# Scores contracted over 98 rows, unit scales and residual sums moved inside the chunks, three weight loads issued elsewhere

**Trace summary.** How to read it: one execution, slowest core, us unless ns; L and a number is a source line. 1 busy time by engine, 2 the same in 40 slices (tenths; PEclk the granted TensorE clock), 3 DMA queues, 4 the chain that set the end, 5 groups by cost and what they waited for, 6 DMA issues and landing times.

```text
span 1162.6 us, 16775 instructions
## 1 busy us (share of the span) xinstructions
PE 1057.1 (91%) x5552; PEld 495.6 (43%) x5552; DVE 959.5 (83%) x1995; ACT 448.9 (39%) x742; POOL 572.3 (49%) x571
## 2 busy tenths in 40 slices
PE   4837879898899879899999999999999999999997
PEld 3322424334344333444444444444444444444443
DVE  7656998888889675699998998998988989989963
ACT  3244445555556534233333333333333333333321
POOL 5142638677686554345435444444354354454442
PEclk8887979999999979999999999999999999999998
DMA  6935445666766773333334334323333333343341
GB/s 181 297 120 126 129 139 120 184 166 147 196 149 163 187 178 96 87 88 77 82 88 94 71 79 95 86 71 86 88 79 77 88 86 70 87 95 71 79 87 43
DMA packets 227669, 131.66 MB, mean 113 GB/s; under 512 B 178845, under 2 KB 193961, under 8 KB 227370
## 3 DMA queue, kind: packets, MB, share of 16 engines
q1 hardware_dynamic: 224048, 124.56, 43.2%
q10 hardware_dynamic: 3578, 6.56, 1.8%
HBM read 57.42 MB, written 19.66 MB: 66 GB/s over the span
## 4 chain that ended last, share of the span: by engine, by line
PE 68%; DVE 17%; DMA 6%; POOL 4%; issue 3%; ACT 2%; SPq 1%; ACTq 0%; DVEq 0%; POOLq 0%
PE bank L1541 39%; PE bank L1558 19%; DVE nm L968 3%; PE bank L588 3%; DVE xc L955 2%; PE bank L646 2%; PE bank L674 2%; POOL ohl L418 2%; PE bank L658 1%; DMA qs<-nl 1%; POOL ql L414 1%; DVE w_unit L1035 1%; PE bank L567 1%; DMA xc<-in_x_dram 1%; DVE st L934 1%
## 5 line engine op out<-in xcount | busy, mean ns | idle before, releaser
L1541 PE MATMUL bank<-gate_up,qf 128*128 128x512 f16 (+1 forms) x2304 | 465.0, 363 | 6.6 <-DVE xr L978 4.0
L1541 PEld LDWEIGHTS bank<-gate_up,qf 128*128 128x128 f16 x2304 | 226.2, 98 | 243.9 <-issue 7.2
L1558 PE MATMUL bank<-down_w,h_across 128*128 128x512 f16 x1056 | 235.8, 382 | 5.0 <-DMA h_across<-h_parts 5.0
L1491 POOL TENSOR_TENSOR h<-h,hsn 128x512 f32<-128x512 f32 (+1 forms) x96 | 93.2, 985 | 153.9 <-DVE hsn L1688 153.9
L1558 PEld LDWEIGHTS bank<-down_w,h_across 128*128 128x128 f16 x1056 | 103.9, 98 | 128.6 <-issue 9.1
L1606 ACT ACTIVATE bank<-h 128x512 f32<-128x512 f32 (+1 forms) x96 | 54.3, 566 | 237.1 <-DVE h L1662 237.1
L1499 POOL TENSOR_TENSOR h_parts<-h,h_parts 128x512 f16<-128x512 f32 (+1 forms) x96 | 101.8, 1074 | 0.0
L1643 DVE TENSOR_TENSOR h<-sg,bank 128x512 f32<-128x512 f32 (+1 forms) x96 | 61.1, 636 | 42.2 <-ACT sg L1589 42.1
L1597 ACT CAST h_parts<-h 128x512 f16<-128x512 f32 (+1 forms) x96 | 55.9, 583 | 102.5 <-POOL h L1491 102.5
L968 DVE TENSOR_REDUCE nm<-bank 128x4 f32<-128x512 f32 x128 | 81.2, 679 | 13.1 <-PE bank L605 13.1
L1333 POOL TENSOR_TENSOR xc<-xc,xs 128x512 f32<-128x512 f32 x32 | 33.9, 1058 | 114.6 <-DVE xc L1328 114.6
(11 more groups left out here) (183 smaller groups left out, 1664.7 us busy)
## 6 DMA issues: line engine op xcount, KB each, us to landing
qs<-qh SPq DMA_DIRECT2D x64, 128.0 KB
xr<-in_x_dram SPq DMA_DIRECT2D x8, 1024.0 KB, 5.4
x_after_attention<-xr SPq DMA_DIRECT2D x32, 256.0 KB, 2.9
xc<-x_after_attention SPq DMA_DIRECT2D x32, 256.0 KB, 2.9
yr<-x_after_attention SPq DMA_DIRECT2D x32, 256.0 KB, 3.0
out_dram<-yr SPq DMA_DIRECT2D x32, 256.0 KB, 2.0
xc<-in_x_dram SPq DMA_DIRECT2D x7, 1024.0 KB, 6.2
qs<-ql SPq DMA_DIRECT2D x32, 128.0 KB
```

The costliest lines, as they stand in the source:

```text
L1491: g.tensor_tensor(blocks(hb[p][:, a:b]), blocks(hb[p][:, a:b]), per_block(hsn[:, a // BLK:b // BLK], WIDE[c] // BLK), ALU.mult).then_inc(s ...
L1541: m = mm(bank[GU_BANKS[c][half]][:, 0:WIDE[c]], xt[:, a, :], w[:, kt, col:col + WIDE[c]], start=n == 0, stop=n == 3 * KT - 1)
L1558: m = mm(bank[7][:], across(ft, h), w[:, ft, :], start=ft == 0 and n == 0, stop=ft == FT - 1 and n == 2)
```

**Old kernel.**

| what | value |
|---|---|
| time, median of 3 runs | 1166.37 us (1166.16 to 1171.83) |
| time of the profiled execution | 1164.44 us |
| its span | 1162.6 us |
| PE, PEld | 1057.1 us (91%), 495.6 us (43%) |
| DVE | 959.5 us (83%) |
| ACT | 448.9 us (39%) |
| POOL | 572.3 us (49%) |
| 60 to 80 us: PE, DVE busy, granted clock | 11.18 us, 17.18 us, 0.90 |
| 80 to 100 us: PE, DVE busy, granted clock | 8.72 us, 3.09 us, 0.58 |
| 100 to 130 us: PE, DVE busy, granted clock | 25.65 us, 28.15 us, 0.94 |
| chain that ended last, by engine | PE 68%, DVE 17%, DMA 6%, POOL 4% |

**Reference program.**

```python
def _L0_xattn_ref(q, k, v, Wq, bq, Wk, bk, Wv, bv, Wo, bo):      # 16 heads of 32
    qh, kh, vh = heads(q @ Wq + bq), heads(k @ Wk + bk), heads(v @ Wv + bv)
    scores = jnp.einsum('bhqd,bhkd->bhqk', qh, kh) * scale
    attn = jax.nn.softmax(scores, axis=-1)
    out = jnp.einsum('bhqk,bhkd->bhqd', attn, vh)
    return concat(out) @ Wo + bo

def _L0_ffn_ref(x, w_gate, w_up, w_down):                        # 512 -> 1408 -> 512
    # each linear quantises x and w in blocks of 16: max|.|/6 is a block's scale,
    # values are rounded to the grid 0, 0.5, 1, 1.5, 2, 3, 4, 6 and scaled back
    h = silu(fp4_linear(x, w_gate)) * fp4_linear(x, w_up)
    return fp4_linear(h, w_down)

x = x + jnp.tanh(g_xattn[0]) * _L0_xattn_ref(_layernorm(x), ctx_512, ctx_512, ...)
x = x + jnp.tanh(g_ffn[0]) * _L0_ffn_ref(_layernorm(x), w_gate, w_up, w_down)
```

**Change tried.** Six things are changed. (1) The two score products contract over 98 rows instead of 128, and the clearing of rows 98 to 127 of `ks` and both `qs` buffers on POOL is gone, with the semaphore `qs_clear`. (2) The SP queue issues the load of the raw down weights (`dn_raw`), with its wait for the second reduction of the gate weights, in chunk 0 behind the two DMAs of the maxima rows instead of before chunk 0; the next chunk's query stack stands behind it. (3) The ACT queue issues the loads of the raw gate and up weights before the query weights are split, behind a wait for the first x chunk, and no longer after the first transposed x is copied. (4) DVE computes the block scales of the next chunk's units (`unit_scales`) after the second of four head groups instead of after the fourth. (5) POOL adds the residual's bias tiles (`residual`) two after the first two `unit_low`, one after `rd_low` and one after the last `unit_low`, instead of all four at the start of the chunk. (6) In the last chunk the residual stays whole.

```diff
--- before.py
+++ after.py
@@ -159,7 +159,7 @@
         cout = fac[:, 7:8]
         ph.close()
 
-        names = ("const_step qs_clear x_half ld_wq ld_wo ld_b ld_g ld_s ld_o ld_k ld_v ident_ok const_ok tanh_ok ctx_ps ctx_t_ok "
+        names = ("const_step x_half ld_wq ld_wo ld_b ld_g ld_s ld_o ld_k ld_v ident_ok const_ok tanh_ok ctx_ps ctx_t_ok "
                  "bcol_ok k_ps "
                  "kf_ok v_ps mx_ok mx_t md_ok mx_b mx_rd chain_setup fac_ok wsplit_h wsplit_l k_h k_l ks_dma vs_ok bo_ok "
                  "st_ok ln_a ve_ok rstd_ok shift_ok xn_ok xt_ps xt_hi xt_lo q_ps qf_ok qh_ok ql_ok m_ps m_red "
@@ -176,6 +176,7 @@
         w_st = [sem(f"w_st{n}") for n in range(6)]
 
         last = NCH - 1
+        ROWS = 3 * DK + 2
         STACK = 16 * (3 * G + 1)
 
         def xchunk(rows, row):
@@ -322,7 +323,9 @@
                     sp.dma_start(qs[p][3 * DK:3 * DK + 1, :, :], nh[:, :]).then_inc(s["nm_dma"], 16)
                     sp.dma_start(qs[p][3 * DK + 1:3 * DK + 2, :, :], nl[:, :]).then_inc(s["nm_dma"], 16)
                     if i == 0:
-                        sp.wait_ge(s["qs_clear"], 1)
+                        sp.wait_ge(s["wred_g"], 2)
+                        sp.wait_ge(s["wsplit_l"], 3)
+                        sp.dma_start(dn_raw, w_down.rearrange("(t p) n -> p t n", p=P)).then_inc(ld_raw[2], 16)
                     if i < last:
                         stack_q(i + 1)
                     if i == last:
@@ -346,8 +349,6 @@
                 sp.wait_ge(s["k_l"], 1)
                 stack_k(2, kl)
                 stack_q(0)
-                sp.wait_ge(s["wred_g"], 2)
-                sp.dma_start(dn_raw, w_down.rearrange("(t p) n -> p t n", p=P)).then_inc(ld_raw[2], 16)
                 for i in range(NCH):
                     body(i)
 
@@ -381,9 +382,8 @@
                 link(g.memset(half, -0.5))
                 link(g.memset(ones, 1.0))
                 link(g.memset(zero, 0.0))
-                link(g.memset(ks[3 * DK:P, :, :, :].bitcast(f32), 0.0))
-
-                link(g.memset(ks[3 * DK:3 * DK + 2, :, :, :], MAXROW))
+                g.memset(ks[3 * DK:ROWS, :, :, :], MAXROW).then_inc(s["const_ok"], 1)
+                pool.wait_ge(s["const_ok"], 1)
 
                 def norm_stats(i):
 
@@ -392,8 +392,6 @@
                     pool.wait_ge(s["rstd_ok"], i + 1)
                     g.tensor_tensor(shift, negmean, rstd, ALU.mult).then_inc(s["shift_ok"], 1)
 
-                g.memset(qs[0][3 * DK:P, :, :].bitcast(f32), 0.0).then_inc(s["const_ok"], 1)
-                pool.wait_ge(s["const_ok"], 1)
                 g.memset(sumw[:], 0.0)
                 link(g.memset(spread[:], 0.0))
                 for hg in range(HG):
@@ -421,9 +419,9 @@
                     pool.wait_ge(s["rdh_ok"], i + 1)
                     g.tensor_tensor(rdl[:], rd[:], rdh[:], ALU.subtract).then_inc(s["rdl_ok"], 1)
 
-                def residual(i):
+                def residual(i, t0=0, t1=TC):
                     pool.wait_ge(s["xr_in"], 16 * (i + 1))
-                    for t in range(TC):
+                    for t in range(t0, t1):
                         g.tensor_tensor(xr[:, t, :], xr[:, t, :], bo_b[:], ALU.add).then_inc(s["xr_ok"], 1)
 
                 def unit_scaled(w):
@@ -447,13 +445,14 @@
                     here = units[i]
                     if i == 1:
                         pool.wait_ge(s["bo_ok"], 1)
-                    if i >= 1:
+                    if i == last:
                         residual(i - 1)
-                    if i == last:
                         tiles.rstd(pool, 0, 0)
                     if i < last:
                         for w in before[0:2]:
                             unit_low(w)
+                        if i >= 1:
+                            residual(i - 1, 0, 2)
                         pool.wait_ge(qs_dma[i % 2], STACK * (i // 2 + 1))
                         q_low(i + 1, 0)
                     for w in (before[2:4] if i < last else before[0:3]):
@@ -461,9 +460,13 @@
                     if i >= 1:
                         rd_low(i - 1)
                     if i < last:
+                        if i >= 1:
+                            residual(i - 1, 2, 3)
                         q_low(i + 1, 1)
                         for w in before[4:]:
                             unit_low(w)
+                        if i >= 1:
+                            residual(i - 1, 3, 4)
                     else:
                         for w in before[3:]:
                             unit_low(w)
@@ -480,9 +483,6 @@
                     if i == 0:
                         pool.wait_ge(s["wsplit_h"], 4)
                         g.tensor_tensor(wol[:], wo_raw, woh[:], ALU.subtract).then_inc(s["wsplit_l"], 1)
-                        pool.wait_ge(s["wsplit_l"], 3)
-                        g.memset(qs[1][3 * DK:P, :, :].bitcast(f32), 0.0).then_inc(s["qs_clear"], 1)
-                        pool.wait_ge(s["qs_clear"], 1)
                     if i < last:
                         if here:
                             pool.wait_ge(s["wn_ok"], i)
@@ -602,8 +602,8 @@
                         pe.wait_ge(s["exp_ok"], H * i - 4 + n + 1)
                     for g in range(G):
                         h = hg * G + g
-                        m = mm(bank[2 + n % 4][:, g * LKV:(g + 1) * LKV], qs[p][:, h, t * P:(t + 1) * P],
-                               ks[:, h, p, :], start=g == 0, stop=True, skip_group_check=True)
+                        m = mm(bank[2 + n % 4][:, g * LKV:(g + 1) * LKV], qs[p][0:ROWS, h, t * P:(t + 1) * P],
+                               ks[0:ROWS, h, p, :], start=g == 0, stop=True, skip_group_check=True)
                     m.then_inc(s["m_ps"], 1)
 
                 def max_transposed(i):
@@ -655,7 +655,7 @@
                         n = hg * G + g
                         if n >= 4:
                             pe.wait_ge(s["exp_ok"], H * i + n - 3)
-                        mm(bank[2 + n % 4][:], ks[:, n, p, :], qs[p][:, n, :], start=True, stop=True
+                        mm(bank[2 + n % 4][:], ks[0:ROWS, n, p, :], qs[p][0:ROWS, n, :], start=True, stop=True
                            ).then_inc(s["s_ps"], 1)
 
                 def attend(i, hg):
@@ -782,15 +782,16 @@
                 c.then_inc(s["kf_ok"], 1)
                 act.wait_ge(s["kf_ok"], 1)
                 a.copy(kh, kf).then_inc(s["k_h"], 1)
+                act.wait_ge(x_in, 16)
                 act.dma_start(bv_b[0:1, :], bv.rearrange("(o n) -> o n", o=1)).then_inc(s["ld_s"], 16)
                 act.dma_start(wv_raw, wv.rearrange("(t p) n -> p t n", p=P)).then_inc(s["ld_v"], 16)
                 act.dma_start(bo_b[:], bo.rearrange("(o n) -> o n", o=1).to_broadcast([P, D])).then_inc(s["ld_o"], 16)
+                act.dma_start(gu_raw[:, 0, :, :], w_gate.rearrange("(t p) n -> p t n", p=P)).then_inc(ld_raw[0], 16)
+                act.dma_start(gu_raw[:, 1, :, :], w_up.rearrange("(t p) n -> p t n", p=P)).then_inc(ld_raw[1], 16)
                 act.wait_ge(s["fac_ok"], 2)
                 for c in wq_halves:
                     a.activation(wqh[:, :, c], wq_raw[:, :, c], ACT.Copy, scale=cwq).then_inc(s["wsplit_h"], 1)
                 x_high(0)
-                act.dma_start(gu_raw[:, 0, :, :], w_gate.rearrange("(t p) n -> p t n", p=P)).then_inc(ld_raw[0], 16)
-                act.dma_start(gu_raw[:, 1, :, :], w_up.rearrange("(t p) n -> p t n", p=P)).then_inc(ld_raw[1], 16)
                 act.wait_ge(s["ld_g"], 32)
                 a.activation(tg, gates[:, 0:1], ACT.Tanh)
                 a.activation(ffn_gate_t, gates[:, 1:2], ACT.Tanh).then_inc(s["tanh_ok"], 1)
@@ -1118,6 +1119,8 @@
                                 moments(i + 2)
                             if hg == 1:
                                 stats(i + 2)
+                                if i >= 1:
+                                    unit_scales(i + 1)
                             if hg == 2:
                                 normalise(i + 2)
                     if i == 0:
@@ -1125,8 +1128,6 @@
                     if i == 1:
                         down_maxima(3)
                         down_maximum()
-                    if 1 <= i < last - 1:
-                        unit_scales(i + 1)
 
                 def powers(a, b):
 
```

**Effect.** The changed kernel takes 1133.61 us (median of 4 runs, 1132.31 to 1139.12) against 1166.26 us of the kernel before (4 runs, 1163.07 to 1171.83).

A forecast was written before the change was run, and what follows sets the result against it. The prediction took chunk 0 to be bound by one DMA, the low maxima row behind the down weights. It summed 14 + 1.5 + 2 + 2.5 = 20 us off 1166.4 us to 1147 us, range 1135 to 1157.

The forecast's parts named there:

- The maxima row behind the down weights: Chunk 0: both maxima rows issued ahead of the down weights' load should land near 77 us, 14 us less.
- The next query stack: Beside the first chunk's attention, behind the moved load: not needed until about 100 us, so no new wait expected.
- 2 us of slow-clock work behind that stall: Chunk 0, behind the low row's stall: part of the work at granted clock 0.58 should come back, 2 us.
- The unit scales and residual sums at the borders: Five chunk borders: moving scales (4.36 us, into 1.43 us idle DVE time) and sums gains 0.5 us each, 2.5 us in all.
- The gate and up loads: Before the first score product: earlier loads free the queue for the first query stack; the 1.78 us pause mostly goes, 1.5 us.
- The shorter contraction: Score products over 98 rows: the number of streamed columns stays as it is, so nothing gained.

**Why the prediction was wrong: the right sign, and a cost at the chunk borders taken for the work's own.**

The kernel became 32 us faster; 19 were forecast, with a range that ended 1.4 us above the result. The outcome has two main causes of about equal size.

The first is the wait for the maxima row. With the down weights' load alone moved behind the maxima rows, the kernel took 1151.8 us, a ratio of 0.9849 (0.9817 to 0.9881), or 17.6 us off 1166.

The second is a collision at the chunk borders. GpSimd's residual sums ran beside VectorE's unit scales and normalisation and stretched them, and TensorE waited behind them for the low part of x: 15.9 us at five borders, none after the change. Two parts of the change remove most of this, and either of them is enough. With the sums alone moved into the chunk, in the kernel before, it took 1153.34 us, a ratio of 0.9872 (0.9842 to 0.9902), or 14.9 us off. In the changed kernel with the sums put back and the scales left ahead it took 1136.58 us, 0.9728 (0.9684 to 0.9773), and with the scales put back and the sums left moved 1135.48 us, 0.9721 (0.9691 to 0.9751), against 0.9724 for the whole change.

The load and the sums moved alone give 32.5 us together, against 32.2 by the whole change's ratio of 0.9724; by their intervals each of these figures is good to 4 to 6 us.

- **The maxima row behind the down weights, 14 us forecast: right.** The wait between the low row's being ready and the score product fell from 17.55 to 2.83 us, 14.7 us less. The next query stack, now behind the load, made TensorE wait nowhere, as forecast.
- **2 us of slow-clock work behind that stall: wrong in its cause.** The first eight score matmuls and the first eight of the value product took 3.73 and 1.88 us before and take 3.73 and 1.91 us after; the granted clock there was 0.53 and is 0.51. What did come back between the first and the second chunk's low row was another thing: the normalisation of x took 5.08 us beside the residual sums and takes 1.91 us after.
- **The unit scales and residual sums at the borders, 2.5 us forecast: the step that failed.** The forecast took the 4.36 us of the four operations that make the unit scales as their own length, moved them whole into a gap of 1.43 us, and counted 0.5 us a border for scales and sums together. Beside GpSimd's sums they last 4.36 us, alone 2.1 us: the same four operations, left in their old place while only the sums were moved, took 2.1 us. In chunk 1 the same overlap stretched the normalisation from 1.91 to 5.69 us. Between the second and the last chunk's low row, which holds all five borders, the change gave 14.6 us (292.0 before, 277.4 after).
- **What a border gains is more than DVE's shorter operations.** For the border between chunks 2 and 3, the whole gain is 2.36 us: from the low row to the copy of the last of the chunk's four head groups VectorE takes 1.05 us longer (the scales stand ahead of it), the next chunk's first maximum comes 5.15 us sooner behind that copy (5.90 us for 11.05), and from there to the next low row it takes 1.74 us longer. The middle part holds the clock. Before, TensorE waited 3.31 us for the low part of x, and then this:

```profile
218.75 0.39 PE L588 MATMUL bank<-xtl,wqh 128*128 128x512 f16 x1 [3.31 <-DVE xtl L949]
...
220.13 0.63 PE L588 MATMUL bank<-xth,wqh 128*128 128x512 f16 x1
220.56 0.63 PE L588 MATMUL bank<-xtl,wqh 128*128 128x512 f16 x1
```

  After, the same product follows the transposes without a wait:

```profile
191.64 0.39 PE L588 MATMUL bank<-xtl,wqh 128*128 128x512 f16 x1
...
193.16 0.38 PE L588 MATMUL bank<-xth,wql 128*128 128x512 f16 x1
193.37 0.38 PE L588 MATMUL bank<-xth,wqh 128*128 128x512 f16 x1
```

  Before, these matmuls start 0.43 us apart, after 0.21 us: the lower and the upper level of the clock, 1.2 and 2.4 GHz. The first fifteen, from the one that waited on, took 4.94 us before and take 3.24 us after, so of the 5.15 us 3.31 are the wait and 1.7 the clock. From that copy to the first maximum the mean granted clock was 0.85 and is 1.00; between chunks 1 and 2, where that piece went from 14.0 to 7.5 us, it was 0.55 and is 1.00. At the last of the five borders TensorE waited 1.73 us before, the clock stayed at 1.00, and the change gave nothing (44.78 us from low row to low row, and 44.94 after). The forecast counted the clock behind the first stall, and nothing for it at the borders.
- **The 1.74 us at the end are the price.** The sums' parts now stand ahead of GpSimd's other work, which ends later; GpSimd's share of the chain that ended last rose from 4% to 10%. With the sums alone put back, the piece from the first maximum to the next low row took 15.04 us, as before (15.03), where the changed kernel has 16.77. TensorE's waits for GpSimd from 95 to 400 us (in total, times, longest), first the one of the kernel before, then those of the kernel after:

```profile
PE bank L646 <- POOL ohl L418: 0.9, 3, 0.4
```

```profile
PE bank L646 <- POOL ohl L416: 7.9, 17, 1.0
PE bank L626 <- POOL rdl L420: 7.0, 5, 3.0
```

- **The gate and up loads, 1.5 us forecast: not shown.** The pause of 1.78 us before the first score product did go, but the second x chunk landed 12.59 us after the wait for it began instead of 9.93 (10.62 to 12.59 in the three profiles with early loads, 9.44 to 10.06 in the five with late ones), and the first low row came 1.4 us later. Over these eight profiles the first low row comes about 1.8 us sooner with the early loads, within the spread. In the changed kernel with these loads alone put back it took 1138.83 us, a ratio of 0.975 (0.9714 to 0.9785), whose interval holds the whole change's 0.9724.
- **The shorter contraction, nothing forecast: right.** Alone it gave a ratio of 1.0 (0.9973 to 1.0026), with 228 ns a matmul for 227.
- **Neither the scales' place nor the sums' is worth anything to be told from the spread once the other is moved.** With the sums moved, the scales' new place gains 5.5 us at the border behind chunk 1 and loses 0.4 to 0.8 us at each of the next three. With the scales moved, TensorE waits for the low part of x at no border, though one normalisation took 5.13 us beside the sums. No run moved the scales alone.

The Trainium skill, in "SBUF — State Buffer", section "SBUF: two separate sides", says that VectorE in a two-port mode and GpSimd take a shared pair of SBUF ports by an exclusive lock, held for a whole instruction. The trace agrees as far as it shows it: four tiles of the normalisation took 5.69 us beside four sums of 5.49 us in all, and 1.91 us without them. That the normalisation ran in a two-port mode no row shows.

What stays open: why 1.9 us come off between the last low row and the end (735.8 us for 737.7). Across the eight profiles that last part ran from 735.8 to 740.1 us, with no order by what was changed, so I read nothing from it.

**What to carry to other kernels.**

Before an operation's length goes into a sum, compare it with its shortest twin in the same trace; if it is two or three times as long in some places, look at what the neighbouring engine does at that moment. If a third engine waits behind the two, taking them apart is where the gain lies, and either of them can be the one that moves. When two parts of a change may cure the same thing, put each back alone: either of the two runs, read by itself, would have called the part that it put back worthless. A wait of TensorE can cost more than its own length, so look at the granted clock behind it: here a wait of 3.31 us was followed by 1.7 us lost to the lower level, while at the borders with waits of 0.91 to 1.16 us the clock stayed at 1.00. And in a queue that issues in order, a large prefetch belongs behind the small transfer that somebody waits for.

**What the runs showed of the hardware.**

- VectorE's TENSOR_SCALAR from SBUF to SBUF in f32 is slowed by a GpSimd TENSOR_TENSOR beside it, by the residual sums and by the low parts of the weights alike: 0.25 to 0.32 us became 0.73 to 1.32 us (192 columns), 1.91 us became up to 5.69 us (four tiles of 512 columns). RECIPROCAL (1.35 us for 192 columns) and the subtraction that reads PSUM (2.47 and 2.48 us for four tiles) kept their times. GpSimd's four sums took 5.15 to 5.62 us beside them, and 4.93 us where nothing slowed them.
- The score matmuls over 98 of 128 rows take as long as over 128 (228 and 227 ns); the granted clock was 0.956 and 0.957.
- After a pause of 3.31 us at one border TensorE's matmuls first started 0.22 us apart, then, from about 1 us on, 0.43 us apart for about 3 us, then 0.22 us apart again. Fifteen of them took 4.94 us, and 3.24 us in the same product without the pause.
